# Attention values products over 512 queries in one piece, at another place in the key tile

**Profile.** How to read it: one execution, slowest core, us unless ns; L and a number is a source line. 1 busy time by engine, 2 the same in 40 slices (tenths; PEclk the granted TensorE clock), 3 DMA queues, 4 the chain that set the end, 5 groups by cost and what they waited for, 6 DMA issues and landing times.

```text
span 2282.2 us, 31517 instructions
## 1 busy us (share of the span) xinstructions
PE 1917.5 (84%) x9728; PEld 822.9 (36%) x9729; DVE 1104.6 (48%) x1481; ACT 953.2 (42%) x1663; POOL 263.3 (12%) x215
## 2 busy tenths in 40 slices
PE   6799969999799675859999999999998449999980
PEld 2334423333244232323333333333332336666650
DVE  4662258775211415348777677677761301111115
ACT  3331237667311424324676577567676102112220
POOL 5042010000200203110000000000001230000005
PEclk9899979999899797968999999999999569999995
DMA  9011141001000003250000000000001710000003
GB/s 334 22 41 34 15 102 29 27 28 38 23 0 0 5 0 45 31 124 8 9 15 9 9 16 8 9 9 15 1 2 41 302 59 27 28 28 28 28 25 110
DMA packets 64104, 96.04 MB, mean 42 GB/s; under 512 B 11504, under 2 KB 56752, under 8 KB 62074
## 3 DMA queue, kind: packets, MB, share of 16 engines
q1 hardware_dynamic: 60922, 86.21, 13.1%
q0 software_dynamic: 3072, 8.39, 1.2%
HBM read 65.20 MB, written 28.97 MB: 41 GB/s over the span
## 4 chain that ended last, share of the span: by engine, by line
PE 56%; issue 7%; DVE 4%; ACT 2%; POOL 2%; DMA 1%; SPq 1%; DVEq 0%; ACTq 0%; POOLq 0%
PE ps L1159 10%; PE ps L1117 9%; PE ps L517 9%; PE ps L1807 8%; PE ps L1183 8%; PE ps L1822 5%; PE ps L1464 2%; DVE arena L1316 2%; PE ps L441 1%; PE ps L1218 1%; POOL arena L1921 1%; PE ps L1815 1%; DMA qparts<-arena 1%; ACT arena L1875 1%; PE ps L1801 1%
## 5 line engine op out<-in xcount | busy, mean ns | idle before, releaser
L1265 ACT ACTIVATE arena<-ps 128x512 f32<-128x512 f32 x1088 | 596.3, 598 | 281.1 <-PE ps L1183 280.7
L1316 DVE TENSOR_REDUCE arena<-ps 128x1 f32<-128x802 f32 (+1 forms) x512 | 498.0, 990 | 144.4 <-PE ps L1117 135.0
L517 PE MATMUL ps<-arena 128*128 (+1 forms) x832 | 383.2, 621 | 73.5 <-DVE arena L1605 23.2
L1117 PE MATMUL ps<-arena 97*128 97x401 bf16 (+2 forms) x1280 | 351.9, 358 | 47.4 <-DVE arena L1316 18.8
L1183 PE MATMUL ps<-arena 100*128 100x512 bf16 x1088 | 374.6, 386 | 5.4 <-issue 4.8
L1159 PE MATMUL ps<-arena 128*32 128x256 f32 x4352 | 348.9, 393 | 0.6 <-ACT arena L1265 0.3
L517 PEld LDWEIGHTS ps<-arena 128*128 128x128 f32 x832 | 164.1, 199 | 291.6 <-issue 291.6
L1807 PE MATMUL ps<-arena 128*128 x608 | 198.9, 470 | 29.2 <-ACT arena L1875 29.2
L1117 PEld LDWEIGHTS ps<-arena 97*128 97x128 bf16 x1280 | 96.1, 99 | 252.3 <-issue 123.5
L2002 DVE TENSOR_TENSOR arena<-ps,arena 128x352 f32<-128x352 f32 x76 | 40.0, 526 | 269.6 <-ACT arena L1882 197.5
L1313 DVE TENSOR_REDUCE arena<-ps 128x2 f32<-128x1024 f32 x128 | 154.5, 1221 | 27.7 <-PE ps L1117 27.2
(11 more groups left out here) (187 smaller groups left out, 1452.1 us busy)
## 6 DMA issues: line engine op xcount, KB each, us to landing
arena<-in_experts_w SPq DMA_DIRECT2D x8, 2176.0 KB, 17.6
arena<-qparts SPq DMA_DIRECT2D x192, 64.0 KB, 2.3
qparts<-arena SPq DMA_DIRECT2D x48, 128.0 KB, 2.0
rows_in<-arena SPq DMA_DIRECT2D x1, 5120.0 KB, 34.4
arena<-in_ctxT SPq DMA_DIRECT2D x3, 1664.0 KB, 8.7
kparts<-arena SPq DMA_DIRECT2D x24, 208.0 KB, 2.4
arena<-kparts SPq DMA_DIRECT2D x12, 416.0 KB, 14.6
arena<-rows_in SPq DMA_DIRECT2D x38, 128.0 KB, 2.1
```

What stands on the lines that cost most here:

```text
L517: ins = eng.matmul(out, w[:, k, m * P:(m + 1) * P], x[:, k, tok(c)], start=k == 0, stop=k == ktiles - 1)
L1117: ins = eng.matmul(slot_banks(s_static)[:, x, 0:n_keys], Qst[0:97, ring, heads[x], q * P:(q + 1) * P], Kst[0:97, at_head(ring * HG + heads ...
L1265: eng.activation(probs[:, keys_of(u, kt) % 2, h, :], ring_bank(r), ACT.Exp, bias=0.0).then_inc(ring_read.sem, 1)
L1316: eng.tensor_reduce(MX[:, par, heads[0] * QT + q, n % 2:n % 2 + 1], got, AX.XY, ALU.max).then_inc(slot_free.sem, 1)
```

**Starting point.**

| what | value |
|---|---|
| time, median of three runs (lowest, highest) | 2284.11 us (2283.30, 2284.43) |
| span of the profiled execution (the records hold no other time for it) | 2282.2 us |
| PE busy | 1917.5 us, 84% |
| DVE busy | 1104.6 us, 48% |
| ACT busy | 953.2 us, 42% |
| L1183, score products | x1088, 374.6 us busy |
| L1159, values products (two records for each product) | x4352, 348.9 us busy, mean 393 ns |
| L1265, exponentials | x1088, mean 598 ns |
| L1316, wide item on DVE | x512, mean 990 ns |
| L1313, narrow item on DVE | x128, mean 1221 ns |

**Reference program.**

```python
q = q.reshape(B, L, NUM_HEADS, HEAD_DIM)
k = k.reshape(B, S, NUM_HEADS, HEAD_DIM)
v = v.reshape(B, S, NUM_HEADS, HEAD_DIM)
attn = jnp.einsum('blhd,bshd->bhls', q, k) * SCALE
attn = jax.nn.softmax(attn, axis=-1)
out = jnp.einsum('bhls,bshd->blhd', attn, v)
out = out.reshape(B, L, DIM)
return out @ w_out.T + b_out
```

**Change tried.** The values products of a key tile, which were two pieces of 256 queries (behind score products 2 and 3), become one piece of 512 queries. A table by the number of items in the key tile sets the order: with two or more items the piece is the last step of the key tile, with one or none it stands ahead of score product 3. The denominators' product stands behind score product 1 in both attentions; it was behind the second values piece in the narrow one.

```diff
-            PV_CUTS = 2
-            PVW = CH // PV_CUTS
-
+            KEY_TILE = {0: (0, 1, 2, "pv", 3), 1: (0, 1, "item", 2, "pv", 3),
+                        2: (0, "item", 1, 2, "item", 3, "pv"), 3: ("item", 0, "item", 1, 2, 3, "item", "pv")}
...
-                    yield ("scores", kt, 0)
-                    if mine[0] is not None:
-                        yield ("item",) + mine[0]
-                    yield ("scores", kt, 1)
-                    if kt == AT_DEN and u > 0 and not window:
-                        yield ("den",)
-                    yield ("scores", kt, 2)
-                    if has_values:
-                        yield ("pv",) + values + (0,)
-                    if mine[1] is not None:
-                        yield ("item",) + mine[1]
-                    yield ("scores", kt, 3)
-                    if has_values:
-                        yield ("pv",) + values + (1,)
-                    if kt == AT_DEN and u > 0 and window:
-                        yield ("den",)
-                    if mine[2] is not None:
-                        yield ("item",) + mine[2]
+                    for place in KEY_TILE[len(mine)]:
+                        if place == "pv":
+                            if kt > 0 or u > 0:
+                                yield ("pv",) + values
+                        elif place == "item":
+                            yield ("item",) + mine.pop(0)
+                        else:
+                            yield ("scores", kt, place)
+                            if kt == AT_DEN and place == 1 and u > 0:
+                                yield ("den",)
...
-                def values(w, kt, cut):
-                    at = cut * PVW
+                def values(w, kt):
                     for h in range(HG):
-                        ins = eng.matmul(o_bank[32 * h:32 * h + 32, at:at + PVW], Vaug[:, kt, (w % 4) * HG + h, :],
-                                         probs[:, keys_of(w, kt) % 2, h, at:at + PVW],
-                                         start=kt == 0 and cut == 0, stop=kt == n_kt - 1 and cut == PV_CUTS - 1,
+                        ins = eng.matmul(o_bank[32 * h:32 * h + 32, :], Vaug[:, kt, (w % 4) * HG + h, :],
+                                         probs[:, keys_of(w, kt) % 2, h, :], start=kt == 0, stop=kt == n_kt - 1,
                                          skip_group_check=True)
-                    if cut == PV_CUTS - 1:
-                        ins.then_inc(pv_done.sem, 1)
+                    ins.then_inc(pv_done.sem, 1)
```

More of the change, by code:

```diff
@@ L982, in plan @@
                 for kt in range(n_kt):
-                    mine = items[PAIRS * kt // n_kt:PAIRS * (kt + 1) // n_kt] + [None] * 3
+                    mine = items[PAIRS * kt // n_kt:PAIRS * (kt + 1) // n_kt]
                     values = (kt - 1, 0) if kt else (n_kt - 1, -1)
-                    has_values = kt > 0 or u > 0
-                    yield ("scores", kt, 0)
-                    if mine[0] is not None:
-                        yield ("item",) + mine[0]
-                    yield ("scores", kt, 1)
-                    if kt == AT_DEN and u > 0 and not window:
-                        yield ("den",)
-                    yield ("scores", kt, 2)
-                    if has_values:
-                        yield ("pv",) + values + (0,)
-                    if mine[1] is not None:
-                        yield ("item",) + mine[1]
-                    yield ("scores", kt, 3)
-                    if has_values:
-                        yield ("pv",) + values + (1,)
-                    if kt == AT_DEN and u > 0 and window:
-                        yield ("den",)
-                    if mine[2] is not None:
-                        yield ("item",) + mine[2]
+                    for place in KEY_TILE[len(mine)]:
[8 more added lines that the diff above has]
+                                yield ("den",)
                     if kt == AT_TURN and u < 7:
@@ L1185, in unit @@
                         elif what == "pv":
-                            _, kt, before, cut = step
+                            _, kt, before = step
                             if before:
@@ L1190, in unit @@
                                 ring_read.wait(eng, ring_before(i) + (ring_place(u, ("scores", kt, HG - 1)) + 1))
-                            if kt == 0 and cut == 0 and u > 0:
+                            if kt == 0 and u > 0:
                                 o_copied.wait(eng, i)
-                            values(u + before, kt, cut)
+                            values(u + before, kt)
                         elif what == "item":
@@ L1224, in _ @@
                 ring_read.wait(eng, ring_before(16))
-                for cut in range(PV_CUTS):
-                    values(7, n_kt - 1, cut)
+                values(7, n_kt - 1)
                 denominators(8, 16, 0)
@@ L1272, in unit @@
                             log_den(u, i, to_invert)
-                        elif step == ("pv", n_kt - 1, -1, PV_CUTS - 1):
+                        elif step == ("pv", n_kt - 1, -1):
                             copy_o(u, i)
```

**Estimate beforehand.** TensorE was taken as the limit in the two attention stages. The sum was written as 2284 - 60 - 10 + 9 + 4 = 2219 us, with 8 chances in 10 of lying between 2205 and 2246 us.

**After the run.** Change in run time: -2.8%.

The changed kernel takes 2220.77 us (median of four runs, 2217.74 to 2224.70); the kernel before took 2284.27 us on the same chip. The ratio is 0.9723, with a 95% interval of 0.9706 to 0.9739: 63.5 us less.

A forecast was written before the change was run, and what follows sets the result against it.

The forecast's parts named there:

- The saving of 0.235 us in 254 key tiles, 60 us: Attention key tiles: one 512 piece takes 1.01 us instead of 2 x 0.57 and is entered once, 254 x 0.235 = 60 us.
- The transposition of the maxima, 10 us: Transposition waiting 1.1 us for DVE's last item: the values piece now between them hides about 0.7 us, 15 x 0.7 = 10 us.
- Key tiles with three items, -9 us: Near DVE's pace, and the fourth score may wait for the first exponential: 0.1 us off in 80 to 90 tiles.
- Waits of the denominators for the copy of the outputs, -4 us: Places where the denominators wait for the copy of the outputs: 4 us taken off the gain.
- Key tiles without items, 0 us: The 18 wide key tiles without items fall to ScalarE's pace and give nothing.
- The way to the other side: Four heads overlap less with 512 columns, a piece takes 1.3 us or more: about 2300 us; chance of slower 0.06.

**Why the prediction was right, and where it was not.**

The forecast was 2219 us, between 2205 and 2246 us, and 2220.8 us were measured (2284.3 us before). A unit here is a group of four heads with 512 queries, over 13 key tiles in the wide attention or 4 in the narrow one; items are the score products whose maxima DVE takes, two or three in a wide key tile. The main cause of the gain is that TensorE now goes from its full-width products to the values products (four heads side by side, each in 32 of the 128 columns) and back once in a key tile instead of twice, and each such round costs it about 0.24 us beyond the columns that it streams. In the wide attention a key tile with two items fell from 2.90 to 2.66 us by this. (The prediction took 2.91 us for the whole length of such a key tile. They are a part of one with three items, up to its third; the whole is 3.26 us. Nothing in its sum hangs on this.) With a score product put between two pieces in 160 of the 272 key tiles the kernel took 2264.3 us; with the same two pieces back to back it took 2228.3 us: 36 us for 160 rounds, 0.225 us each.

**The saving of 0.235 us in 254 key tiles, 60 us.** The size is right, the reason given for it is not: the prediction put 0.135 us on leaving and 0.10 us on entering to each piece. It is a price of the change of array shape, not of a piece: two pieces of 256 queries back to back held TensorE for 1.01 us and one of 512 for 1.00 us. With two pieces next to each other in the new order the kernel took those 2228.3 us, which is nearly all of the gain. The data type is not the cause either: the softmax denominators' product is float32 too, but as wide as the array. The score product ahead of it takes no longer than others (0.21 us), and its 512 columns in two records cost 0.87 us; a values piece took 0.43 us more for 512 columns than for 256 (1.00 against 0.57 us), so 0.86 us for 512, which leaves nothing for an exit. The Trainium skill, in "TensorEngine Tiling (Array Packing)", section "Key Properties", says that changing the tiling mode, and not just the tile, drains TensorE. The measured 1.01 us together against 1.24 us apart agree with that; which part of the 0.24 us is draining the traces don't show. They do show that weight loads are no longer hidden there: between full-width products a load starts ahead of its product (1324.04 us for one at 1324.21 us), but the first load of a values piece and the first one behind it start with their products (1322.64 and 1323.64 us) and take about 0.1 us each. Whether this is the cost itself or only goes with it was not tested.

**The transposition of the maxima, 10 us.** The prediction had the values piece hide about 0.7 us of DVE's last reduction in 15 wide units. The mechanism held, the size was too small: the start of the transposition came 1.60 us after the last item before (1.25 us longer than an item takes), and now 1.23 us after the start of a piece of 1.00 us, so 1.02 us less, 15 us in all. With the last item moved behind the piece again the wide units lost 1.03 us each; the whole kernel then took 2257.4 us, as the narrow units lost a further 1.32 us each, a cover that they had had before the change too.

**Key tiles with three items, -9 us.** The prediction took off 0.1 us in 80 to 90 of them, as they come near DVE's pace and the fourth score may wait for the first exponential. Right in size: a plain one gained 0.09 us and not 0.24 us. So 0.15 us was lost in five of the six in a wide unit (not in the one with the denominators' product), about 11 us in 15 units. It was the second reason, not the first. In them scores 1, 2 and 3 follow each other and take 0.81 us; the trace shows the weight load of the fourth score product waiting for ScalarE, which is still reading the first one's bank, as the PSUM ring has three.

**Waits of the denominators for the copy of the outputs, -4 us.** They didn't come: the product takes 0.86 us (0.87 before), and its key tile gained the whole 0.26 us.

**Key tiles without items, 0 us.** Mis-sized: the 18 wide ones, counted as neutral, lose 0.18 us each. In the last unit a key tile took 2.22 us before and takes 2.40 us now, with a wait for ScalarE of 0.26 us in each. ScalarE makes four exponentials in 2.07 us there and then idles 0.33 us, as no score product is ready: the 1.00 us piece stands ahead of the fourth one. This is about 3 us of the 4.2 us given back after the last transposition.

**What the sum left out.** At the two places in the wide attention where the loop over chunks returns, the change gained 2.6 and 2.9 us beyond the 3.41 us of a regular unit, 5.5 us in all. Behind both places TensorE was granted half of its full clock for 6 us in the profiled execution of before and the full clock in that of the changed kernel. Nothing ties this to the change: four other kernels with one or two pieces had such a slow stretch behind both places. It was luck. The 5.5 us offset the 3 us just named and about 2.5 us in the narrow units, where the transposition starts 1.17 us after the piece ahead of it and not 1.00 us, 15 times. The closeness of the total to the forecast owes something to these cancelling.

**The way to the other side** was that four heads overlap less well with 512 columns, with 1.3 us or more for a piece. They overlap as before, 1.00 us. The real danger was another one: with one piece of 512 at the place of the former first piece the kernel took 2280.6 us, nothing gained. The 1.00 us piece was there too, but the items stood in a bunch behind it, TensorE stood 0.46 us for DVE five times in a unit, and the wide unit came to 42.26 us (42.07 before the change). So how the other steps are placed around the piece decides whether the saving shows. With one piece and otherwise the order of before the kernel took 2242.2 us, 21 us more than the changed one. About 15 us of it are the item that now stands ahead of the piece where the transposition follows (the 1.03 us in each wide unit above). A further part is that the third item no longer stands behind the piece: there, five key tiles in a wide unit lost 0.25 us each to a wait for DVE (while five others did not lose the 0.15 us that they lose in the changed kernel), which had run dry during the piece and then had three maxima to take in a row. The two profiled executions also differ by 5.6 us where the loop returns.

**What to carry to other kernels.**

Where TensorE is the limit, count how often it changes between full-width and column-tiled products, and put tiled products together; whether they are one instruction or two matters little. Then check what the longer stretch does to the other engines: the items that feed them must be spread before and after it, and a step that depends on such an engine (here the transposition) is best put behind the long stretch, which covers its wait. Where ScalarE is the limit, here the key tiles without items, the same long stretch costs time.

**What the runs showed of the hardware.**

The place where TensorE's loop returns in the wide attention costs more than its instructions. Of the three units that multiply out a chunk's outputs, the two with the return last 54.32 and 54.60 us in the kernel before and the third, behind which the loop ends, 49.13 us; in the changed kernel they last 48.29, 48.33 and 45.96 us. The return shows as an "issue" pause. TensorE's timeline, first of the kernel before, then of the changed one:

```profile
1277.43 0.60 PE L1183 MATMUL ps<-arena 100*128 100x512 bf16 x1 [2.30 <-issue]
...
1279.49 1.08 PE L1159 MATMUL ps<-arena 128*32 128x256 f32 x8
...
1283.72 0.60 PE L1183 MATMUL ps<-arena 100*128 100x512 bf16 x2
```

```profile
1246.33 0.39 PE L1170 MATMUL ps<-arena 100*128 100x512 bf16 x1 [2.18 <-issue]
```

Before, TensorE's products took twice as long for about 6 us after the pause, a piece 1.01 us instead of 0.57 us: these are products at 1.2 GHz instead of 2.4 GHz (the granted clock was 0.50 of full speed from 1277.43 to 1283.43 us, and 1.00 from 1285 to 1290 us). In the changed kernel the clock stayed at 1.00 from 1242 to 1250 us. TensorE had been idle for 2.30 us ahead of the one and 2.18 us ahead of the other. The two places in one profiled execution of each kernel:

| kernel | instructions | pause, us | granted clock in the 6 us behind it |
|---|---|---|---|
| before, two pieces apart | 31517 | 2.30, 2.47 | 0.50, 0.50 |
| changed, one piece | 27165 | 2.18, 2.23 | 1.00, 1.00 |
| two pieces back to back, new order | 31517 | 3.40, 3.36 | 0.72, 0.72 |
| one piece, order of before | 27165 | 3.11, 3.04 | 0.72, 0.50 |
| one piece at the place of the first | 27165 | 2.72, 2.62 | 1.00, 0.72 |
| last item behind the piece at the transposition | 27165 | 2.58, 2.65 | 0.72, 0.72 |
| score product between two pieces | 31517 | 3.01, 3.27 | 0.72, 0.72 |

The queue of instruction fetches moved 66 packets and 1.08 MB in the kernels with 31517 instructions and 50 packets and 0.82 MB in those with 27165. The pause does not follow this: kernels of the smaller size paused 3.11 us and 2.18 us, and the kernel before, of the larger size, paused less than three of them. What sets its length stays open. What it and the clock behind it cost shows in one comparison: with the two pieces back to back the unit with the loop's return lasts 51.18 us against 48.29 us in the changed kernel. Two such places give 5.7 us of the difference between these two kernels, which is 7.5 us in the medians and 11.4 us in the profiled executions.
